# Window search in 16-bit rows of 128, a reordered start, and PSUM homes by chunk size in a graph layer

## What was changed

The row search: rows are 128 destinations long in place of 125 and begin at any edge; the row and the pick matrix of the TensorE product are bf16 in place of f32; two f32 values of each row (its first destination and the first one behind it) are made by a further small ScalarE instruction into `heads`. The start: SyncE in place of ScalarE asks for the weights; the searches of blocks 2 and 3 move behind the keys of block 0. The last part: a PSUM home for each chunk, given by its size, so that five chunks in place of four have their first-layer rows put in ahead of the first `add_leaky`.

```diff
-HR = 125
-R = E // HR
-ROW_MARGIN = 31
+HR = 128
+ROW_SPAN, ROW_MARGIN = P * HR, 4096
...
-    return max(0, min(b * BN * E // (N * HR) - ROW_MARGIN, R - P))
+    return max(0, min(b * BN * E // N - ROW_MARGIN, E - ROW_SPAN))
...
-def load_weights(act, t, W0, b0, We, be, S):
+def load_weights(sp, t, W0, b0, We, be, S):
-    act.dma_start(t["wi"], W0[:, 0:F]).then_inc(S["wi_in"], 16)
...
-        rows = [sb(f"rows{i}", [P, HR + 2], F32) for i in range(2)]
+        rows = [sb(f"rows{i}", [P, HR + 1], BF16) for i in range(2)]
+        heads = [sb(f"heads{i}", [P, 2], F32) for i in range(2)]
-        pick = [sb(f"pick{i}", [P, P], F32) for i in range(2)]
+        pick = [sb(f"pick{i}", [P, P], BF16) for i in range(2)]
...
             for b in range(2):
                 load_rows(sp, b)
+            sp.dma_start(wi, W0[:, 0:F]).then_inc(S["wi_in"], 16)
             load_inputs(sp, {"x": xf}, x, S, range(1))
             for b in range(2, ROW_RING):
                 load_rows(sp, b)
+            load_weights(sp, {"wj": wj, "we": we, "bi": bi, "bj": bje, "be": be_t[:, :]}, W0, b0, We, be, S)
             sp.wait_ge(win_in[0], 32)
...
             for b in range(2):
                 count_row(b)
                 start_of(b)
-                find_below(b + 2)
-                pick_rows(b + 2)
             ready_own_weights()
...
+            largest(0)
+            make_keys(0)
+            for b in range(2, 4):
+                find_below(b)
+                pick_rows(b)
             for b in range(2, 4):
                 count_row(b)
                 start_of(b)
-            largest(0)
-            make_keys(0)
...
-            for b in range(4):
+            for b in range(2):
                 find_rows(b)
             for m in range(OWN_FIRST):
                 turn_x(m)
                 if m >= 1:
                     own_product(m - 1)
             turn_keys(0)
+            for b in range(2, 4):
+                find_rows(b)
             own_product(OWN_FIRST - 1)
-            pe.wait_ge(S["starts_known"], 4)
+            pe.wait_ge(S["starts_known"], 2)
...
-                a.activation(rows[b % 2][:, 0:HR + 1], (rows_i[b % ROW_RING] if b < LATE else late_rows_i)[:, :],
-                             ACT.Identity, bias=shift[:, b:b + 1]).then_inc(S["rows_float"], 1)
+                given = (rows_i[b % ROW_RING] if b < LATE else late_rows_i)
+                a.activation(heads[b % 2][:, :], given[:, 0:HR + 1:HR], ACT.Identity, bias=shift[:, b:b + 1])
+                a.activation(rows[b % 2][:, 0:HR], given[:, 0:HR], ACT.Identity, bias=shift[:, b:b + 1])\
+                 .then_inc(S["rows_float"], 1)
...
-            load_weights(act, {"wi": wi, "wj": wj, "we": we, "bi": bi, "bj": bje, "be": be_t[:, :]}, W0, b0, We, be, S)
-            for b in range(2, 4):
-                float_rows(b)
             for m in range(OWN_FIRST):
                 x_turned(m)
                 if m >= 1:
                     own_out(m - 1)
+            for b in range(2, 4):
+                float_rows(b)
             tables(0)
...
-        return {2: S["s1_ready"], 3: S["scaled"]}
+        return {3: S["s1_ready"], 4: S["scaled"]}
...
-    RB, XB, VB = 2, 4, 4
+    RB, XB = 2, 4
+    AHEAD = 5
+    X1_HOME = ((0, 0), (0, 2), (1, 0), (2, 0), (3, 0), (0, 0), (1, 0), (2, 0))
+    V_HOME = ((0, 0), (0, 4), (1, 0), (2, 0), (3, 0), (0, 0), (1, 0), (2, 0), (2, 4))
+    HOME_LEFT = {5: 2, 6: 3, 7: 4, 8: 4}
+    ADD_AFTER = {3: (5,), 4: (6,), 5: (7, 8)}
...
-                for c in range(VB):
+                for c in range(AHEAD):
                     add_x1(c)
                 pe.wait_ge(U["center_ready"], 2 * turn + 2)
                 for c in range(LC + 1):
                     add_leaky(c)
-                    if VB <= c + 2 <= LC:
-                        add_x1(c + 2)
+                    for n in ADD_AFTER.get(c, ()):
+                        add_x1(n)
```

More of the change, by code:

```diff
@@ L114, in first_row @@
 def first_row(b):
-    return max(0, min(b * BN * E // (N * HR) - ROW_MARGIN, R - P))
-LATE = min(b for b in range(NB) if first_row(b) == R - P)
-assert all(first_row(b) + P < R for b in range(LATE))
+    return max(0, min(b * BN * E // N - ROW_MARGIN, E - ROW_SPAN))
+LATE = min(b for b in range(NB) if first_row(b) == E - ROW_SPAN)
 def early(k):
@@ L183, in load_inputs @@
                              x[(NB - 1) * BN:N, :].rearrange("(p t) f -> t p f", t=2)[half]).then_inc(S["x_in"][k], 16)
-def load_weights(act, t, W0, b0, We, be, S):
+def load_weights(sp, t, W0, b0, We, be, S):
     row = lambda a: a.rearrange("(o n) -> o n", o=1).to_broadcast([P, F])
-    act.dma_start(t["wi"], W0[:, 0:F]).then_inc(S["wi_in"], 16)
     for out, in_ in ((t["wj"], W0[:, F:2 * F]), (t["we"], We),
                      (t["bi"], row(b0[0:F])), (t["bj"], row(b0[F:2 * F])), (t["be"], row(be))):
-        act.dma_start(out, in_).then_inc(S["w_in"], 16)
+        sp.dma_start(out, in_).then_inc(S["w_in"], 16)
 def layers(nc, block, x, src, dst, ea, W0, b0, We, be, keep, scratch):
@@ L269, in layers @@
         few_ps = keys_ps[:, 2:4, :]
-        row_ps = lambda b: (pair_ps[b // 2][:, b % 2, 0:HR + 2] if b < 4 else keys_ps[:, 2, 0:HR + 2])
+        row_ps = lambda b: (pair_ps[b // 2][:, b % 2, 0:HR + 1] if b < 4 else
+                            keys_ps[:, 2:4, :].rearrange("p a n -> p (a n)")[:, 0:HR + 1])
         turn_ps = [x_ps[:, :, :].rearrange("p a (b n) -> p (a b) n", n=P), e_ps]
@@ L297, in load_rows @@
             engine.dma_start(rows_i[b % ROW_RING][:, :],
-                             bass.AP(tensor=dst.tensor, offset=first_row(b) * HR, ap=[[HR, P], [1, HR + 1]]))\
+                             bass.AP(tensor=dst.tensor, offset=first_row(b), ap=[[HR, P], [1, HR + 1]]))\
                   .then_inc(rows_in[b % ROW_RING], 16)
@@ L302, in load_late_rows @@
             engine.wait_ge(S["late_cleared"], 1)
-            at = (R - P) * HR
+            at = E - ROW_SPAN
             engine.dma_start(late_rows_i[0:P - 1, :],
@@ L549, in find_below @@
                 reach(dve, S["picked"], b)
-                dv.tensor_scalar(below[:, :], even[:, :], rows[b % 2][:, 0:1], None, ALU.is_gt).then_inc(S["below"], 1)
+                dv.tensor_scalar(below[:, :], even[:, :], heads[b % 2][:, 0:1], None, ALU.is_gt).then_inc(S["below"], 1)
             def pick_rows(b):
@@ L554, in pick_rows @@
                 reach(dve, S["found"], b - 1)
-                dv.scalar_tensor_tensor(out=pick[b % 2][:, :], in0=even[:, :], scalar=rows[b % 2][:, HR:HR + 1],
+                dv.scalar_tensor_tensor(out=pick[b % 2][:, :], in0=even[:, :], scalar=heads[b % 2][:, 1:2],
                                         in1=below[:, :], op0=ALU.is_le, op1=ALU.mult).then_inc(S["picked"], 1)
@@ L561, in count_row @@
                     dve.wait_ge(S["tabled"], b - 1)
-                dv.tensor_scalar(row_junk[:, :], row_ps(b)[:, 0:HR], th[:, 0:1], float(HR * first_row(b)), ALU.is_lt, ALU.add,
+                dv.tensor_scalar(row_junk[:, :], row_ps(b)[:, 0:HR], th[:, 0:1], float(first_row(b)), ALU.is_lt, ALU.add,
                                  accum_out=cnt[:, b:b + 1]).then_inc(S["row_counted"], 1)
@@ L566, in start_of @@
                 dve.wait_ge(S["row_counted"], b + 1)
-                first = row_ps(b)[:, HR + 1:HR + 2]
+                first = row_ps(b)[:, HR:HR + 1]
                 dv.tensor_scalar(start_i[:, b:b + 1], cnt[:, b:b + 1], first, float(E - WE), ALU.add, ALU.min)
@@ L725, in _ @@
             for i in range(2):
-                dv.tensor_copy(rows[i][:, HR + 1:HR + 2], base_i[:, :])
+                dv.tensor_copy(rows[i][:, HR:HR + 1], base_i[:, :])
             step(dv.tensor_copy(th[:, :], th_i[:, :]))
@@ L734, in _ @@
                 start_of(b)
-                find_below(b + 2)
-                pick_rows(b + 2)
             ready_own_weights()
-            dve.wait_ge(S["consts"], CONSTS)
             dv.memset(total[:, :], 0.0)
             step(dv.tensor_copy(ebase[:, :], ebase_i[:, :]))
+            largest(0)
[3 more added lines that the diff above has]
+                pick_rows(b)
             for b in range(2, 4):
@@ L988, in _ @@
                 for s in range(SL):
+                    if b == 0 and s == 1:
+                        pe.wait_ge(S["starts_known"], 4)
                     if b < NB and s < slots(b):
@@ L1214, in _ @@
             bias_rows(NB - 1)
-        return {2: S["s1_ready"], 3: S["scaled"]}
+        return {3: S["s1_ready"], 4: S["scaled"]}
 FINISH_SEMS = ("pre_step", "batch_root", "norm_step", "t_by_scalar", "t_by_vector", "r_ready", "turned", "x1_taken", "squared",
-               "std_ready", "center_ready", "xo_ready", "x1_cleared", "x1_in0", "x1_in1", "x1_in2", "x1_in3",
+               "std_ready", "center_ready", "xo_ready", "x1_cleared", *(f"x1_in{c}" for c in range(len(CHUNKS))),
                "kept0", "kept1", "kept2", "kept3", "kept_last")
@@ L1226, in finish_rows @@
     LC = len(CHUNKS) - 1
-    RB, XB, VB = 2, 4, 4
+    RB, XB = 2, 4
```

(34 more changed lines are left out.)

## What the kernel has to compute

```python
# first layer: messages summed at the destination, divided by the in-degree
h = x @ W + b_W
xi, xj = jnp.split(h, 2, axis=-1)
xji = xj[src] + (edge_attr @ W_e + b_We)
in_degree = segment_sum(ones, dst)
x = layernorm(x + xi + segment_sum(xji / (in_degree[dst] + 1e-06), dst))
# second layer: normalised graph convolution, batch norm, leaky ReLU
h = x @ W1
deg = segment_sum(ones, dst with self loops)
norm = rsqrt(deg)[src] * rsqrt(deg)[dst]
o = segment_sum(h[src] * norm, dst) + b
y = (o - o.mean(0)) * rsqrt(o.var(0) + 1e-5) * gamma + beta
out = layernorm(x + where(y >= 0, y, 0.01 * y))
```

## The kernel as it stood

| what | value |
|---|---|
| time, median of 3 runs | 941.71 us (941.57 to 946.58) |
| the profiled execution, its own time | 944.12 us |
| its span in the trace | 942.3 us |
| mean granted TensorE clock | 0.986 |
| TensorE busy | 892.4 us, 95% |
| VectorE busy | 704.6 us, 75% |
| ScalarE busy | 458.9 us, 49% |
| GpSimd busy | 329.6 us, 35% |
| chain that ended last | TensorE 80%, VectorE 11%, issue 4%, ScalarE 3% |
| start of the first one-hot | 19.48 us |
| last work of VectorE ends | 935.82 us |

### Its profile

How to read it: one execution, slowest core, us unless ns; L and a number is a source line. 1 busy time by engine, 2 the same in 40 slices (tenths; PEclk the granted TensorE clock), 3 DMA queues, 4 the chain that set the end, 5 groups by cost and what they waited for, 6 DMA issues and landing times.

```text
span 942.3 us, 30938 instructions
## 1 busy us (share of the span) xinstructions
PE 892.4 (95%) x12235; PEld 796.3 (85%) x12235; DVE 704.6 (75%) x1638; ACT 458.9 (49%) x983; POOL 329.6 (35%) x401
## 2 busy tenths in 40 slices
PE   5768998999999999999999999999999999999995
PEld 4657887988988998989999999999988888888864
DVE  6999899999999998998888998888852111112255
ACT  4755665656665665565565565566542000000035
POOL 2224444555434453554343454344432010111100
PEclk9979999999999999999999999999999999999998
DMA  6428989897877887777687659687667897779645
GB/s 178 109 98 301 373 312 326 293 327 269 317 271 285 315 308 242 254 231 235 234 291 244 234 152 332 210 290 248 229 213 310 323 358 290 266 259 326 247 123 165
DMA packets 96765, 244.76 MB, mean 260 GB/s; under 512 B 42632, under 2 KB 64838, under 8 KB 90726
## 3 DMA queue, kind: packets, MB, share of 16 engines
q1 hardware_dynamic: 94150, 239.03, 72.2%
q0 software_dynamic: 1600, 3.28, 1.1%
q10 hardware_dynamic: 864, 0.39, 0.2%
HBM read 183.82 MB, written 58.85 MB: 258 GB/s over the span
## 4 chain that ended last, share of the span: by engine, by line
PE 80%; DVE 11%; issue 4%; ACT 3%; DMA 1%; SPq 1%; ACTq 0%; DVEq 0%
PE x_ps L868 23%; PE pair_ps L943 18%; PE pair_ps L850 12%; PE e_ps L887 9%; PE x_ps L876 9%; DVE key_oh L611 3%; DVE lo_oh L608 3%; PE j_ps L925 2%; PE pair_ps L952 1%; PE j_ps L926 1%; PE j_ps L973 1%; DMA counts_kept<-counts 1%; DVE streams L631 1%; PE u_vps L1401 1%; ACT counts L1053 1%
## 5 line engine op out<-in xcount | busy, mean ns | idle before, releaser
L1053 ACT CAST counts<-pair_ps 128x784 bf16<-128x784 f32 x391 | 314.6, 817 | 263.2 <-PE pair_ps L850 258.7
L868 PE MATMUL x_ps<-counts,xsplit 128*128 128x256 bf16 (+1 forms) x2450 | 307.8, 271 | 1.4 <-issue 1.4
L608 DVE TENSOR_TENSOR lo_oh<-counter,lo_t 128x1024 bf16<-128x1024 bf16 x391 | 271.6, 695 | 42.6 <-PE pair_ps L850 37.7
L868 PEld LDWEIGHTS x_ps<-counts,xsplit 128*128 128x128 f16 x2450 | 222.1, 98 | 31.4 <-issue 9.2
L611 DVE TENSOR_TENSOR key_oh<-counter,key_t 128x800 bf16<-128x800 bf16 x391 | 235.8, 603 | 0.0
L850 PE MATMUL pair_ps<-key_oh,lo_oh 128*128 128x100 bf16 x3128 | 207.3, 208 | 22.8 <-ACT counts L1053 13.5
L850 PEld LDWEIGHTS pair_ps<-key_oh,lo_oh 128*128 128x128 bf16 x3128 | 181.0, 98 | 39.3 <-DVE key_oh L611 17.2
L887 PE MATMUL e_ps<-streams 128*32 128x128 f32 x3528 | 108.8, 277 | 0.0
L876 PE MATMUL x_ps<-counts,zown 128*128 128x256 bf16 (+1 forms) x840 | 105.8, 269 | 0.0
L887 PEld LDWEIGHTS e_ps<-streams 128*32 128x32 f32 x3528 | 94.9, 111 | 4.9 <-issue 0.7
L943 PE MATMUL pair_ps<-streams,zown 128*128 128x256 bf16 x878 | 99.0, 273 | 0.0
(11 more groups left out here) (179 smaller groups left out, 866.0 us busy)
## 6 DMA issues: line engine op xcount, KB each, us to landing
streams<-in_edge_attr SPq DMA_DIRECT2D x196, 576.0 KB, 10.4
counts_kept<-counts SPq DMA_DIRECT2D x10, 1600.0 KB, 8.4
streams<-counts_kept SPq DMA_DIRECT2D x6, 1600.0 KB, 6.4
counts<-counts_kept SPq DMA_DIRECT2D x4, 1600.0 KB, 6.4
counts_kept<-counts SPq DMA_DIRECT2D x2, 3136.0 KB, 12.5
streams<-counts_kept SPq DMA_DIRECT2D x2, 3136.0 KB, 14.5
edst<-in_dst SPq DMA_DIRECT2D x196, 4.5 KB
streams<-in_x SPq DMA_DIRECT2D x3, 1024.0 KB, 5.4
```

What stands on the lines that cost most here:

```text
L608: dv.tensor_tensor(lo_oh[:, at % RING, :, :, :], counter[:, :, :].unsqueeze(1).to_broadcast([P, SW // 2, P, 2]), pairs(lo_t[b % 2][:, w]). ...
L868: last = nc.tensor.matmul(x_ps[:, 0, 0:n], xsplit[:, q // 2, q % 2, :], by_hi[:, q // 2, :], start=(q == 0), stop=(q == 2 * HS - 1))
L1053: a.copy(out.rearrange("p h (g n) -> p h g n", g=2), pair_ps[at % 2][:, :, 0:4 * KW].rearrange("p g (n h) -> p h g n", h=HI)[:, 0:HS]).the ...
```

## Measured

Change in run time: -0.33%.

The changed kernel takes 938.64 us (median of 22 runs, 936.75 to 943.58), the kernel before 941.75 us (22 runs, 939.93 to 946.58) in the same sessions. The ratio is 0.9967, with a 95% interval of 0.9955 to 0.9979: 3.1 us less, between 2.0 and 4.2. That is within 0.5% and clear of noise.

What follows compares the result with a forecast made beforehand. The prediction took TensorE to bound the kernel from the fifth of 40 slices nearly to the end. Savings of 4.0 + 0.3 + 0.9 = 5.2 us from 941.7 gave 936.5 us, range 930.5 to 941.5.

Steps and rivals of the forecast that it cites:

- 4.0 us from the searches: Loop over blocks: 21 searches in TensorE's stream save 0.2 us each, 4.2 us, counted as 4.0 for blocks 1 and 2.
- 0.3 from the start: Start: own products move some 3 us forward, but blocks 2 and 3 take some 3.5 us before the first one-hot; 0.3 gained.
- 0.9 from the last part: Last part: one add of 1.72 us leaves the chain, first `add_leaky` about 1.1 us later, ScalarE nearly full; 0.9 us gained.
- faster by over 0.5%: Whole kernel: the outcome given a chance of 0.50, against 0.45 for within 0.5% and 0.05 for slower by over 0.5%.
- TensorE bounds the kernel from the fifth of the 40 slices: Loop: TensorE sets the time nearly to the end, so what leaves its stream there shortens the kernel; 21 searches save 4.2 us.
- The price of one: Loop: one f32 search costs 0.28 us, the 16-bit one an estimated 0.08 us, so each search saves 0.2 us.
- The first half of the reasoning: Start: x is turned from about 7.5 us, moving the own products some 3 us forward, their third copy from 18.53 to 15.5.
- The strongest way to the other side: Loop searches already hidden behind VectorE's keys; start's 3.5 us and last part's 1.1 us added in full: 946.3 us.

## Afterwards

### Why the prediction was right in direction and too large in size

The forecast was 936.5 us with a range of 930.5 to 941.5; measured were 938.64 us. It came from three terms: 4.0 us from the searches, 0.3 from the start, 0.9 from the last part, 5.2 together. Measured are 3.1 (2.0 to 4.2). The likelier of the outcomes forecast, faster by over 0.5% (0.50), didn't come; the ratio of 0.9967 is within 0.5% (0.45).

**The main cause of the gain** is the row search in TensorE's stream: as one 16-bit product it costs 0.05 us where the f32 one costs 0.28. With this part alone the kernel took 938.83 us against 941.96, 3.1 us less by the medians and 3.6 by the ratio (2.2 to 5.0), as much as the whole change brings.

**The step that failed: "TensorE bounds the kernel from the fifth of the 40 slices".** It was read from the page's row of TensorE's busy tenths, with a 9 in every slice from the fifth to the 39th, and led to counting 20 of the 21 searches in the loop over blocks as full savings. The price of one was near: forecast 0.2 us (0.28 less an estimated 0.08 for the 16-bit product, which took 0.05), measured 0.228 in blocks 10 to 21. The number of blocks in which it counts was wrong. In most of blocks 1 to 6 VectorE's one-hots set the pace and TensorE waits for them. Three measurements show it. Block 4 took 25.98 and 25.99 us with the 16-bit search, 25.99 to 26.00 in three executions with the f32 one (26.92 in a fourth) and 25.97 with the f32 one issued twice, where each block of 13 to 17 took 27.95, 28.18 and 28.41. Seven further products in each of blocks 13 to 18 cost 9.2 us; the same 42 products in blocks 1 to 6 cost 2.5 us, or 3.3 among runs with a mean granted clock of 0.990 or more. And the chain of waits through blocks 3 to 5 runs over VectorE. The windows of the changed kernel show both regimes (stretch; its length, busy time of TensorE, its weight loads, VectorE, ScalarE, GpSimd; granted clock; DMA):

```profile
110.00:190.00 80.00, 75.56 (x1219) 67.55 (x1216) 80.00 (x196) 52.43 (x108) 38.36 (x46) 1.00 0.92 336
405.00:600.00 195.00, 194.78 (x3014) 177.28 (x3012) 179.09 (x420) 116.49 (x238) 84.66 (x98) 1.00 0.73 248
```

From 110 to 190 us VectorE is busy for all of 80.00 us and TensorE for 75.56; from 405 to 600 us TensorE is busy for 194.78 of 195.00 and VectorE for 179.09. A share of 75.56 in 80.00 prints as a 9 too. The chain of waits through the same two stretches of the changed kernel names the one-hots in the first,

```profile
by line: DVE key_oh L612 30.2%; DVE lo_oh L609 27.8%; issue 14.3%; DVE streams L632 8.4%; DVE zown L717 2.7%; DVE v L705 1.9%; DVE vo L698 1.3%; DVE junk L583 1.0%; DVE lo L596 1.0%; DVE key L586 1.0%; DVE row_junk L563 1.0%; DVE key L582 1
...
by line: PE x_ps L869 38.5%; PE pair_ps L851 21.4%; PE x_ps L877 19.2%; PE e_ps L888 15.1%; PE j_ps L926 2.7%; PE j_ps L927 1.7%; PE e_ps L896 0.8%; PE keys_ps L904 0.2%; PE keys_ps L915 0.2%; PE keys_ps L914 0.2%; issue 0.1%
```

and TensorE's products in the second. The Trainium skill, page "Perfetto Trace Analysis", section "Optimization Strategy", says that a kernel can have regimes in which the most-contended engine changes; the trace agrees, and here the change comes between blocks 6 and 10. From block 3 on each block carries four more products for the second layer than the one before it (`x_ps<-counts,zown`, 4 in block 3 and 48 from block 14 on), while VectorE's work stays as it is. With the blocks counted that way the term is 2.7 us from blocks 10 to 21 and 0.1 to 0.3 from blocks 7 to 9, some 2.9 together, where the search alone brought 3.1. What blocks 1, 2, 5 and 6 saved can't be read from these traces, as executions of the same code differ there by more.

**The start: forecast 0.3 us gained, measured about nothing or a small loss.** The first half of the reasoning held: the first layer's own products moved forward (their third copy out of PSUM from 18.53 to 15.91 us, forecast 15.5). The two searches put behind them took back more than that, so the first one-hot started at 19.68 us where it had started at 19.48. The turning of x began when x had landed, at 8.15 us and not at 7.5. With the start alone changed the kernel took 942.81 us against 941.96, ratio 1.0009 (0.9993 to 1.0024). Not foreseen was the clock: after a stretch in which TensorE is busy less (1.35 of 3.00 us) it is granted 1.2 GHz for 3.4 us, and the mean granted clock of the runs with the new start is lower (median 0.983 in place of 0.987). That this makes the 0.85 us between the medians is argued and not shown; the interval holds zero, and ScalarE's first copy of counts of block 1 stood at 53.73 us with the start alone changed and at 53.96 before, so the start itself had lost nothing by then.

**The last part: forecast 0.9 us, measured 0.75.** From the end of the last product to the end of VectorE's work it took 29.10 us before and 28.35 after, and 28.34 with this part alone. The forecast had one add of 1.72 us leaving the chain and some of it paid back, by a first `add_leaky` 1.1 us later and by a nearly full ScalarE. The add left, and the first `add_leaky` did start 0.94 us later (6.44 us after the last product in place of 5.50). But most of that delay was made up before the first full chunk (8 tiles), which started 0.34 us later. The rest of the loss was elsewhere: TensorE waited 0.36 us for VectorE's leaky rows (`u_r`) where the add had stood, and a later step between full chunks took 0.28 us more (3.87 in place of 3.59). So the size came out near, 0.98 us given back where 0.8 was forecast, but partly by another way.

The strongest way to the other side was that the searches are hidden behind VectorE and the delays of the start and the last part come in full, 946.3 us. Its first half was true for part of the first six blocks and false for the rest; the delays didn't come in full.

### What to carry to other kernels

Before a saving per block is multiplied by the number of blocks, ask of each part of the loop which engine the other one waits for there: the busy times of one window side by side, or the chain of waits through it, and not a digit in tenths. The cheapest test is to add work and not to take it away: the same instruction issued several times in one part of the loop and then in another gave 2.5 and 9.2 us for the same 42 products, far clearer than the 3.1 us that the change itself moved. Look at the granted clock of such runs too, since the median times of two groups that differ in it (0.9925 and 0.987 here) differ by that as well. And where two executions of the same code differ by 3 us in one stage (here blocks 1 to 6), two traces settle only the stages, or the single blocks, in which several executions agree to some hundredths.

### What the runs showed of the hardware

In a full stream, an f32 product of 128 x 127 by 128 that follows one with the same operands adds 0.225 us (block length 28.41 in place of 28.18 us, and 29.75 with seven more), though each of its two records lasts 0.275 us. From its start to that of a 16-bit product behind it, a single one takes 0.28 us, and a 16-bit one 0.05.

Most of the late blocks repeat to 0.01 us from block to block and from kernel to kernel (28.18 us in the kernel before and with the start or the last part alone), with single ones longer by 0.2 to 0.3 us in three of the executions and one by 1.1 us behind the blocks with eight searches. The early blocks, where VectorE sets the pace and the DMA share from 110 to 190 us is 0.88 to 0.95, are where the executions of one kernel part, from 159.77 to 166.34 us over blocks 1 to 6 with one f32 search in each; why is not shown.

The time of a run goes with its mean granted clock: of 35 runs of the kernel before, the nine at 0.990 or more had a median of 940.2 us and the others one of 942.9.
